# Local attention of the last layer as one stream over all batches, with scores taken twice

## The diff under test

The loop over the batches becomes one stream of 16 steps (`BLOCKS`), each of four heads of a batch. In step u TensorE takes the scores of four heads with queries on the partitions, VectorE reduces their negated maxima, TensorE transposes these into rows, and VectorE adds them to spare rows of the queries, which meet ones in the keys. Two steps later TensorE takes the scores again, with keys on the partitions; they come out with the maximum taken off, and ScalarE's exponential writes them so that they can be multiplied with the values as they are. The matmuls of both passes alternate between row groups and between four banks. Projections, norm and output of other batches stand at fixed places among the steps; queries, keys and values have a second set of buffers. The residual sum takes two token tiles at once. The left-out helpers (projections, norm, copies, normalisation, residual sum, value bias) do for one batch what those of before do.

```diff
+local_sets = [(qT, kT), (hid[:, 0:4, :], hid[:, 4:8, :])]
...
@@ ScalarE @@
+    def local_layer(L):
+        def exponential(s, r):
+            i = G * s + r
+            if s >= 2 and r == 0:
+                act.wait_ge(pv_done.handle, pv_done.before(L, s - 1))
+            act.wait_ge(second_psum.handle, second_psum.before(L, i + 1))
+            act.activation(hT[:, i % 8, :], S[i % 2][:, :], ACT.Exp, scale=QSC).then_inc(exp_ready.handle, 1)
...
+        act.wait_ge(biasM_ready.handle, biasM_ready.before(L, 1))
+        for u in range(-3, BLOCKS + 6):
+            b, c, s = u // 4, u % 4, u - 2
+            for half in range(2):
+                if 0 <= s < BLOCKS:
+                    exponential(s, 2 * half)
+                    exponential(s, 2 * half + 1)
+                if half == 0:
+                    if c == 2 and b + 1 < B:
+                        masked(b + 1, 1, k_psum, k_ready)
+                    if c == 3 and b + 1 < B:
+                        values(b + 1)
+                else:
+                    if c == 0 and 0 <= b - 2 < B:
+                        attended(b - 2)
+                    if c == 1 and 1 <= b + 1 < B:
+                        rolled_out(b + 1)
+                    if c == 3 and b + 1 < B:
+                        masked(b + 1, 0, q_psum, q_ready)
+                    if 0 <= u - 3 < BLOCKS:
+                        sums_out(u - 3)
@@ TensorE @@
+    def local_layer(L):
+        def scores(u, s, half):
+            pairs = (2 * half, 2 * half + 1)
+            if 0 <= s < BLOCKS:
+                if half == 0:
+                    pe.wait_ge(mrow_ready.handle, mrow_ready.before(L, s + 1))
+                if s or half:
+                    pe.wait_ge(exp_ready.handle, exp_ready.before(L, G * s + 2 * half))
+            if 0 <= u < BLOCKS:
+                if u or half:
+                    pe.wait_ge(max_ready.handle, max_ready.before(L, G * u + 2 * half))
+                if half == 0:
+                    pe.wait_ge(q_ready.handle, q_ready.before(L, u + 1))
+                    pe.wait_ge(k_ready.handle, k_ready.before(L, u + 1))
+            for v in range(NT):
+                blk = slice(v * P, (v + 1) * P)
+                for j in pairs:
+                    if 0 <= s < BLOCKS:
+                        q, k = local_sets[s // 4 % 2]
+                        x = mm(S[j % 2][:, blk], k[rows(j), s % 4, blk], q[rows(j), s % 4, blk], start=True, stop=True)
+                        if v == NT - 1:
+                            x.then_inc(second_psum.handle, 1)
+                    if 0 <= u < BLOCKS:
+                        q, k, r = *local_sets[u // 4 % 2], rows((j + 2) % G)
+                        x = mm(F[j % 2][:, blk], q[r, u % 4, blk], k[r, u % 4, blk], start=True, stop=True)
+                        if v == NT - 1:
+                            x.then_inc(first_psum.handle, 1)
+        def max_rows(g):
+            pe.wait_ge(max_ready.handle, max_ready.before(L, G * (g + 1)))
+            if g >= 4:
+                pe.wait_ge(tok_ready.handle, tok_ready.before(L, g - 3))
+            elif g:
+                pe.wait_ge(mrow_ready.handle, mrow_ready.before(L, g))
+            for t in range(NT):
+                x = pe.transpose(T[0][:, t * P:(t + 1) * P], negmax[:, g % 2, t, :], ident[:, :])
+            x.then_inc(mrow_psum.handle, 1)
+        def products(s):
+            b, g = s // 4, s % 4
+            if s:
+                pe.wait_ge(ou_ready.handle, ou_ready.before(L, s))
+            if g == 0:
+                pe.wait_ge(v_ready.handle, v_ready.before(L, 2 * b + 2))
+            pe.wait_ge(exp_ready.handle, exp_ready.before(L, G * s + G))
+            for v in range(NT):
+                blk = slice(v * P, (v + 1) * P)
+                for r in range(G):
+                    x = mm(O[rows(r), blk], vzs[b % 2][:, v, head(G * g + r), :], hT[:, (G * s + r) % 8, blk], start=True, stop=True)
+            x.then_inc(pv_done.handle, 1)
+        def tokens(g):
+            pe.wait_ge(ou_ready.handle, ou_ready.before(L, g + 1))
+            pe.wait_ge(mrow_ready.handle, mrow_ready.before(L, min(g + 4, BLOCKS)))
+            if g + 4 > BLOCKS:
+                pe.wait_ge(tok_ready.handle, tok_ready.before(L, g))
+            for t in range(NT):
+                x = pe.transpose(T[0][:, t * P:(t + 1) * P], ous[:, g % 2, t * P:(t + 1) * P], ident[:, :])
+            x.then_inc(tok_psum.handle, 1)
...
+        pe.wait_ge(vz2_ready.handle, vz2_ready.before(L, 2))
+        for u in range(-3, BLOCKS + 6):
+            b, c, s = u // 4, u % 4, u - 2
+            for half in range(2):
+                scores(u, s, half)
+                if half == 0:
+                    if 0 <= u - 3 < BLOCKS:
+                        products(u - 3)
+                    if 0 < u <= BLOCKS:
+                        max_rows(u - 1)
+                    if c == 0 and 0 <= b - 2 < B:
+                        attended(b - 2)
+                    if 0 <= u - 4 < BLOCKS:
+                        tokens(u - 4)
+                    if c == 1 and 1 <= b + 1 < B:
+                        ln_turn(b + 1)
+                    if c == 3 and b + 1 < B:
+                        queries(b + 1)
+                else:
+                    if c == 0 and 0 <= b - 2 < B:
+                        project_out(b - 2)
+                    if c == 1 and b + 1 < B:
+                        keys(b + 1)
+                    if c == 2 and b + 1 < B:
+                        values(b + 1)
@@ VectorE @@
+    def local_layer(L):
+        def maximum(u, j):
+            r = (j + 2) % G
+            i = G * u + j
+            if j == 0 and u >= 2:
+                dve.wait_ge(mrow_psum.handle, mrow_psum.before(L, u - 1))
+            dve.wait_ge(first_psum.handle, first_psum.before(L, i + 1))
+            row = ROW * r + D * (1 - u % 2)
+            dve.tensor_reduce(negmax[:, u % 2, :, row], F[j % 2][:, :].rearrange("p (v k) -> p v k", v=NT), AX.X, ALU.max,
+                              negate=True).then_inc(max_ready.handle, 1)
+        def max_rows(g):
+            q = local_sets[g // 4 % 2][0][:, g % 4, :]
+            dve.wait_ge(mrow_psum.handle, mrow_psum.before(L, g + 1))
+            dve.tensor_tensor(q, q, T[0][:, :], ALU.add).then_inc(mrow_ready.handle, 1)
...
+        for u in range(-3, BLOCKS + 6):
+            b, c = u // 4, u % 4
+            for half in range(2):
+                if 0 <= u < BLOCKS:
+                    maximum(u, 2 * half)
+                    maximum(u, 2 * half + 1)
+                if half == 0:
+                    if 0 < u <= BLOCKS:
+                        max_rows(u - 1)
+                    if c == 0 and 1 <= b + 1 < B:
+                        stats(b + 1)
+                    if c == 1 and 0 <= b - 2 < B:
+                        projected(b - 2, 0)
+                        projected(b - 2, 1)
+                else:
+                    if 0 <= u - 4 < BLOCKS:
+                        normalised(u - 4)
+                    if c == 0 and 1 <= b + 1 < B:
+                        applied(b + 1)
+                    if c == 0 and 0 <= b - 2 < B:
+                        attended(b - 2)
+                    if c == 1 and 1 <= b + 1 < B:
+                        rolled_out(b + 1)
         step.reset()
@@ TensorE, loop over the layers (the other engines alike) @@
+        if L == 3:
+            ln_read(L, None, 1)
+            local_layer(L)
+            top_layer(TOP)
+            continue
         with pe.Fori(0, B) as b:
             ln_read(L, b, 0)
-            if L == 1:
-                pe.wait_ge(cx_loaded.handle, cx_loaded.at(L, b, 1))
-                router_layer(b)
-            else:
-                qkv(L, b, 0, xnT)
-                attention(L, b, ATT[L][0])
-                project_out(L, b, 0)
-                ln(L, b, 1)
-        if L == 3:
-            top_layer(TOP)
+            pe.wait_ge(cx_loaded.handle, cx_loaded.at(L, b, 1))
+            router_layer(b)
```

More of the change, by code:

```diff
@@ L88 @@
 LEAD = 2
+BLOCKS = B * H // G
 class Progress:
@@ L240, in four_layers @@
         tiles = [2 * 64, 4, 2 * 64, H, TILES]
-        soft = [2 * 64, 0, 2 * 64, 0, 0]
-        other = [0, 4, 0, H, TILES]
+        soft = [2 * 64, 0, 2 * 64, H, 0]
+        other = [0, 4, 0, 0, TILES]
         atts = [2, 0, 2, 1, 1]
@@ L254, in four_layers @@
         prep_read = prog("prep_read", [0] * 5, [1 + (B if g else 0) for g in GATE] + [0])
-        modc_ready = prog("modc_ready", [0, 1, 0, 1, 0], [1] * 4 + [0])
+        modc_ready = prog("modc_ready", [0, 1, 0, 0, 0], [1] * 4 + [0])
         cx_loaded = prog("cx_loaded", [1, 1, 1, 0, 1], unit=16)
         cx_used = prog("cx_used", [1, 1, 1, 0, 1], start=1)
[L259 to L264, removed]
+        stats_ready = prog("stats_ready", [NT * n for n in lns], [0, NT, 0, 0, 0])
+        rstd_ready = prog("rstd_ready", lns, [0, 1, 0, 0, 0])
+        xn_ready = prog("xn_ready", [NT * n for n in lns], [0, NT, 0, 0, 0])
+        xT_psum = prog("xT_psum", lns, [0, 1, 0, 0, 0])
```

(185 more changed lines are left out.)

## The program it belongs to

```python
def _self_attn(h, w_qkv, b_qkv, w_so, b_so):
    B, L, _ = h.shape
    qkv = h @ w_qkv + b_qkv
    qkv = jnp.roll(qkv, -SHIFT, axis=1)          # SHIFT = 64
    nw = L // WIN                                # WIN = 128
    qkv = qkv.reshape(B, nw, WIN, 3, H, D)       # H = 16, D = 16
    q, k, v = (qkv[:, :, :, 0], qkv[:, :, :, 1], qkv[:, :, :, 2])
    scores = jnp.einsum('bnqhd,bnkhd->bnhqk', q, k) / jnp.sqrt(jnp.float32(D)).astype(h.dtype)
    attn = jax.nn.softmax(scores, axis=-1)
    o = jnp.einsum('bnhqk,bnkhd->bnqhd', attn, v).reshape(B, L, C)
    o = jnp.roll(o, SHIFT, axis=1)
    return o @ w_so + b_so
...
h = _ln(x) * (1 + sc_msa) + sh_msa
h = _self_attn(h, w_qkv, b_qkv, w_so, b_so)
x = x + h * g_msa
```

## Where the time went without the edit

| what | value |
|---|---|
| median of 3 runs | 3858.11 us (3852.15 to 3862.14) |
| time of the profiled execution | 3848.22 us |
| its span in the profile | 3846.4 us |
| TensorE (PE) busy | 3421.2 us, 89% |
| VectorE (DVE) busy | 2031.8 us, 53% |
| ScalarE (ACT) busy | 1584.8 us, 41% |
| GpSimd (POOL) busy | 616.9 us, 16% |
| chain that ended last | PE 70%, DVE 11%, ACT 8%, POOL 5%, issue 5%, DMA 1% |

### One profiled run, no edit

One profiled execution on the slowest core, in us unless ns is written; L12 is line 12 of the kernel. 1 busy time (PEld: TensorE's weight loads), 2 busy tenths in 40 slices (PEclk: granted clock), 3 DMA queues, 4 the chain that ended last, 5 costly groups with the idle time before them and its releaser, 6 DMA issues.

```text
span 3846.4 us, 44953 instructions
## 1 busy us (share of the span) xinstructions
PE 3421.2 (89%) x16432; PEld 1750.3 (46%) x16432; DVE 2031.8 (53%) x4482; ACT 1584.8 (41%) x2671; POOL 616.9 (16%) x550
## 2 busy tenths in 40 slices
PE   7899898998899998999988998788789999999996
PEld 4333444333555555444344334466564444444444
DVE  3555454562121222466544664144447899898982
ACT  1444444443211121344544444122225567566562
POOL 1000000000000000000000000000003346455464
PEclk8999999998899998899999999787777589888798
DMA  2000000000100001000000000200000000000000
GB/s 91 6 6 1 1 1 6 1 1 30 76 1 5 5 8 72 0 6 6 1 1 1 6 1 1 101 1 0 0 0 12 1 6 1 6 1 6 1 1 11
DMA packets 11417, 46.55 MB, mean 12 GB/s; under 512 B 1376, under 2 KB 5728, under 8 KB 9568
## 3 DMA queue, kind: packets, MB, share of 16 engines
q1 hardware_dynamic: 10656, 42.00, 3.0%
q0 software_dynamic: 576, 2.10, 0.2%
HBM read 42.00 MB, written 2.10 MB: 11 GB/s over the span
## 4 chain that ended last, share of the span: by engine, by line
PE 70%; DVE 11%; ACT 8%; POOL 5%; issue 5%; DMA 1%; another core or an unknown queue 0%; DVEq 0%; SPq 0%; POOLq 0%; ACTq 0%
PE S L1179 13%; PE O L1193 6%; PE A L1697 5%; PE S L1508 4%; ACT pT L739 3%; PE A L1156 3%; PE T L1707 3%; PE S L1431 2%; PE S L1156 2%; PE T L1515 2%; PE T L1290 2%; PE T L1234 2%; DVE tmp L2086 2%; PE T L1280 2%; DVE tmp L2104 2%
## 5 line engine op out<-in xcount | busy, mean ns | idle before, releaser
L739 ACT ACTIVATE pT<-S 128x512 f32<-128x512 f32 x1024 | 558.1, 596 | 921.7 <-PE S L1179 920.6
L1898 DVE TENSOR_REDUCE negmax<-S 128x1 f32<-128x512 f32 x512 | 353.3, 690 | 720.1 <-PE A L1156 569.4
L598 POOL TENSOR_TENSOR pn<-probs 128x512 f32<-128x512 f32 x256 | 325.0, 1273 | 411.1 <-ACT probs L917 404.8
L1179 PE MATMUL S<-W 32*128 32x512 f32 x1024 | 347.2, 659 | 48.9 <-ACT pT L739 47.4
L1179 PE MATMUL S<-stk 32*128 32x512 f32 x1024 | 345.6, 645 | 46.5 <-ACT pT L739 44.8
L1898 DVE TENSOR_REDUCE negmax<-A 128x1 f32<-128x512 f32 x512 | 348.2, 680 | 0.0
L1156 PE MATMUL S<-stk 32*128 32x512 f32 x512 | 306.0, 679 | 12.7 <-DVE negmax L1898 5.5
L1156 PE MATMUL A<-stk 32*128 32x512 f32 x512 | 306.0, 679 | 0.0
L1156 PE MATMUL S<-W 32*128 32x512 f32 x512 | 293.0, 652 | 5.3 <-issue 4.1
L1156 PE MATMUL A<-W 32*128 32x512 f32 x512 | 293.8, 654 | 0.0
L1515 PEld LDWEIGHTS T<-ident,pn 128*128 128x128 f32 x1024 | 128.5, 162 | 247.9 <-issue 170.5
(11 more groups left out here) (355 smaller groups left out, 5985.1 us busy)
## 6 DMA issues: line engine op xcount, KB each, us to landing
W<-in_w SPq DMA_DIRECT2D x4, 2048.0 KB, 12.9
cx<-in_ctxT SPq DMA_DIRECT2D x12, 512.0 KB, 3.7
W<-in_w SPq DMA_DIRECT2D x1, 4358.0 KB, 14.4
W<-in_w SPq DMA_DIRECT2D x1, 3328.0 KB, 16.5
stk<-in_pw SPq DMA_DIRECT2D x2, 1536.0 KB, 6.6
W<-in_w SPq DMA_DIRECT2D x1, 3072.0 KB, 15.0
stk<-in_pw SPq DMA_DIRECT2D x1, 2304.0 KB, 9.0
x_all<-in_x SPq DMA_DIRECT2D x4, 512.0 KB, 14.7
```

The source lines that it names most:

```text
L598: pool.tensor_tensor(pn[:, i % 3, :], probs[:, i % 2, :], probs2[:, i % 2, :], ALU.subtract).then_inc(pn_ready.handle, 1)
L739: act.activation(hT[:, i % 8, :], S[i % 2][:, :], ACT.Exp, scale=QSC).then_inc(exp_ready.handle, 1)
L1179: mm(S[i % 2][:, :], k[rows(r), g, t * P:(t + 1) * P], q[rows(r), g, :], start=True, stop=True).then_inc(second_psum.handle, 1)
L1898: dve.tensor_reduce(negmax[:, gg % 2, t, row:row + 1], F[i % 2][:, :], AX.X, ALU.max, negate=True).then_inc(max_ready.handle, 1)
```

## Timing with the edit

Run time went down by 3.4%.

The changed kernel takes 3723.9 us (median, 3722.82 to 3727.23), against 3855.95 us of the kernel before: a ratio of 0.9658, 95% interval 0.9641 to 0.9674, or 132 us saved. The profiled execution took 3722.82 us, its span is 3720.9 us.

The account below looks back on a forecast made before the run. PE, working one row group at a time, was taken to bound the local attention; sixteen steps at about 215 us plus about 35 for filling and draining make 250 instead of 350, so 3757 us, 3705 to 3820 in eight of ten cases.

Parts of the forecast that it names:

- The direction and the mechanism: Last layer's local attention: interleaving four row groups makes it 250 us instead of 350; faster by over 0.3% given 0.93.
- The rows that the forecast took for this: Layer before: two rounds of four 512-column matmuls on four row groups, 1706.30 to 1707.37, cited as showing that interleaving pays.
- The times on PE: Per step: 1.3 us for each half of the scores, 1.1 for products, 0.65 each for two sets of transposes.
- The step of 13 to 14 us: Local attention: 7.5 us per step at full clock plus 4.5 of projections, norm transposes and output, clock near 0.8.
- filling and draining: Ends of the stream of steps: about 35 us beside about 215 for sixteen steps.
- The start of the comparison: Last layer's local attention before the change, roughly 2521 to 2872 us, taken as 350 us for 64 head tiles.
- VectorE in the loop: Each step: PE waits about 1.6 us for the last two maxima and 0.85 for the addition into the queries.
- The stream: Local attention: projections no longer stop the attention, a part of the 100 us gain without its own size.
- The rival: 128-column matmuls too short to overlap: 32 scores serialise, step 22 us or more, stage 375, kernel 3880; slower given 0.04.

## Review

### Why the prediction was right, and where its sum was off

**The direction and the mechanism** were right. The forecast was 3757 us, 3705 to 3820, because score matmuls of four row groups and products of four column groups would run at once; the kernel took 3723.9 us against 3855.95 before. The main cause: the stage (local attention with its projections) has PE busy 180 us instead of 303, with 1920 records instead of 1600 and at the same clock, because matmuls on four row or column groups overlap. (Busy time times granted clock, summed by half microseconds, fell from 235 us to 139.) With all of them put on one group, in the same order and with the same waits, the kernel took 3886.57 us, 163 us more than the changed kernel and 31 more than before; at full clock 16 score matmuls then took 3.9 us instead of 1.2, and 16 products 3.6 instead of 1.0. The Trainium skill, TensorEngine Tiling (Array Packing), section Key Properties, says that different tiles can load weights and multiply in parallel. The trace agrees: four matmuls of four row groups start within 0.02 us.

The rows that the forecast took for this, of 512-column matmuls in an earlier layer, hold half as many matmuls as it said: a float32 matmul shows as two records, so the eight records between 1706.30 and 1707.37 us are four matmuls and not two rounds of four. That they run side by side is read rightly.

**The times on PE** were well taken. Half a step's scores (16 matmuls) were put at 1.3 us and took 1.1, the 16 products were put at 1.1 and took 1.0, and a set of transposes was put at 0.65 and took 0.60 to 0.63.

**The step of 13 to 14 us** holds in the middle of the stream: the keys of the third batch begin at 2597.90 us and those of the fourth at 2653.49, 55.6 us for four steps, 13.9 each. Its parts are another matter, and that they meet is in part luck. The forecast had 9.5 us of PE work and 2.45 us of waits; with the work at a clock of 0.8 that is 14.3 us, not 13 to 14. From 2597 to 2653 us PE was busy 10.2 us a step, at a mean clock of about 0.85, and idle 3.8.

**A term put too high: filling and draining.** They were put at 35 us beside sixteen steps. The stage took 238 us (2521.4 to 2759.3); sixteen steps of 13.9 are 222, which leaves 16. The steps near the ends are shorter than the middle's, and that pays for most of the ends: by the starts of the products, the first four steps take 46 us, the next four 57, the next four 47. The likely reason, not tested by itself, is that the first batches have no output of earlier ones among their steps and the last none of the next one's projections.

**A term not seen: the fifth norm.** The loop of before computed a norm after its last batch that nobody used, 7.7 us on the path to the next stage. The stream has none.

**The start of the comparison.** The stage was put at 350 us, from 2521 to 2872; with its first norm's transposes and its last residual sum it was 356.7 us (2518.2 to 2874.8). In sum: 100 forecast, plus 7 for this, 7.7 for the norm, and 12 for a stage of 238 instead of 250, is about 126 us. The spans of the two profiles differ by 125.5 us, the medians by 132; the execution of before that was profiled is 8 us shorter than its median.

**VectorE in the loop** was wrong as put: PE was to wait 1.6 us in each step for the last two maxima, and 0.85 us for the addition into the queries. In the profile the addition has its size, 8.7 us in ten waits. For the maxima PE waits 3.1 us ahead of first scores and 1.0 us ahead of second ones, in the whole stage, instead of 26. Projections stand behind the second half of three steps in four, and the reductions run under them. The waits that were not in the forecast are for work of other batches and for ScalarE: 9.6 us for the normed rows ahead of the projections (`xnT`), 9.3 for the turned outputs ahead of the output projection (`atT`), 4.4 for exponentials, 4.1 for the copies of the products. The longest of the second kind, in the changed kernel (start, length, what):

```profile
2629.75 0.30 PE S L1595
2630.91 1.29 DVE negmax L2313 x2
2632.40 0.42 DVE tmp L2330
2632.82 1.29 DVE xn L2346 x4
2634.11 0.67 DVE atT L2360 x2
2634.83 3.30 PE T L1699 x8
```

The copy that PE waits for (`atT`) stands behind maxima, normalisation and the next batch's norm. PE stands still for 4.0 us.

**The stream** was forecast as a part of the gain without a number. It has one: with the stream cut at each batch the kernel took 3806.74 us, 83 us more. Of these, 28 us are idle time of PE. The other 53 are busy time, at a mean granted clock of 0.66 instead of 0.79. About 12 of them would have come at the changed kernel's clock too, since without the stream some half steps have only two row groups at work; about 41 go with the clock.

**The rival**, that 128-column matmuls are too short to overlap and the kernel ends at 3880 us, was wrong about the chip: they do overlap. Its price is near what one group for all cost, 3886.57 us, but in part by luck: it let the scores alone run one by one, at 0.29 us each (0.24 measured), and had the products side by side. Merely putting the matmuls in serial order cost 72 us, 3796.1 us, since consecutive blocks on different groups still overlap in part. With that order and the cut at each batch the kernel took 3879.17 us, 0.5% more than before: the new softmax with half the overlap and no stream saves no time. Part of that is the clock, 0.70 in the stage instead of 0.78. Open is whether the new softmax is needed for the overlap: no run takes the old one, with its subtraction and its transposes of probabilities, through four row groups at once.

### What to carry to other kernels

Count PE's time by groups, not by matmuls: sixteen 32-row score matmuls took 1.2 us on four different groups and 3.9 on one, and a kernel with twice the score matmuls won by 3.4% because it puts four heads next to each other. When a trial reorders matmuls to undo such an overlap, look at the trace whether it did; only putting them on one group showed the whole price. Look up the granted clock before a record's time is called that of full clock. Filling the gaps between independent batches was worth more than the idle time that it removed (83 us for 28), for the most part because the cut kernel was granted 0.66 instead of 0.79.

### What the runs showed of the hardware

- Matmuls on different row groups overlap even when the program lists them in blocks of eight records: 16 score matmuls took 2.75 us in blocks, 1.1 us alternating (both to the next instruction's start), and 3.9 us on one group.
- Sixteen products that all write the same 32 rows took 3.6 us at full clock, no longer than the four times 1.0 us of the kernel before, where each head's had their own rows.
- In the kernel cut at each batch the granted clock was 0.78 in the 36 us between attentions (PE busy 66%) and 0.54 in the 47 us of attention behind them (PE busy 77%, nearly all of it small matmuls side by side). The kernel before ran the attention of its first two batches at 0.81 and 0.68, with PE busy 97% and 99%. The busy share of the records alone doesn't tell the clock. In the changed kernel the clock went up and down too; it was lowest from 2704 to 2732 us, when no projections were left among the steps. Why it fell no run shows.

```profile
2597.00:2625.00 28.00, 22.46 (x272) 14.70 (x272) 9.33 (x18) 11.92 (x21) 2.51 (x2) 0.94 0.01 2
2625.00:2653.00 28.00, 18.33 (x208) 14.90 (x208) 15.12 (x34) 6.86 (x15) 1.27 (x2) 0.75 0.00 1
...
2704.00:2732.00 28.00, 23.33 (x276) 19.14 (x278) 9.09 (x18) 6.41 (x12) 0.00 (x0) 0.52 0.01 1
```

- At the lower level of the clock, 1.2 GHz, the 16 products took 1.86 us instead of 1.01 and the 16 score matmuls 2.0 instead of 1.1 (both to the next instruction's start). No run here shows what the stage would take at full clock throughout.
